# Two instruction orders of a cross-attention and feed-forward kernel: value products behind the scores, and the last scores ahead of other products

## Chip, cores and metric

One core of a Trainium2 chip runs the whole program. The metric is the device time of one execution in microseconds (us), as the median over runs. Five engines work side by side and meet through semaphores only: TensorE (PE, with its weight loads shown apart as PEld), VectorE (DVE), ScalarE (ACT), GpSimd (POOL) and SyncE (SP), which here issues the DMAs.

## What is computed

`x` and the context are 64 x 64 tokens of 128 features, 4096 rows of each.

```
x = x + attention(layernorm(x), ctx)      # 16 heads of 8, 64 x 64 scores per batch entry
    q = n @ Wq.T + bq;  k, v = split(ctx @ Wkv.T + bkv)
    q = rms_norm(q) * q_gamma;  k = rms_norm(k) * k_gamma      # over the 8 of a head
    out = softmax(q @ k.T / sqrt(8)) @ v
x = x + ffn(layernorm(x))                 # 128 -> 512 -> 128
    h = round_to_1/256(n @ w1 + b1)
    h = round_to_1/256(piecewise_linear_gelu(h))
    y = round_to_1/256(h @ w2 + b2)
```

## The kernel before

**Steps.** The 4096 rows are worked in 16 steps of 256 rows for the attention (step numbers s from 0 to 15), and then in 8 groups of 512 rows for the feed-forward part. Every engine has its own list of instructions, written out by hand in the order in which it runs them; nothing moves at run time, and an engine that meets a wait stands still with all that is behind it. So the order of the work is set by four hand-written functions `step(i)`, one for each of PE, ACT, DVE and POOL, run for i from 1 to 13 (DVE and POOL to 12), and by a hand-written list behind each loop, the passage from the attention to the feed-forward part.

**One step's data, in the order of its life.** On PE `transpose_in(s)` turns the normalised x and the context (L1109, L1117). ACT copies them out of PSUM (`copy_in`, L550). PE's `project(s)` then makes five products: bias and k (L1102, L1140), q (L1145), q once more with weights into which the two gammas are folded (L1151), and v (L1155). From the first q and from k ACT takes squares (`square`, L555), DVE sums them by head (`mean_square`, L788), and ACT makes the rate 1/rms as exp(-ln/2) (`rms`, L562 and L568). DVE multiplies the folded q and k by that rate (`normalise`, L795), writes the upper halves as 16-bit numbers (`highs`, L804) and adds the bias to v (`bias_v`, L818). POOL writes the lower halves (`lows`, L442). SP then issues two DMA transposes of these parts (L323), into one of two buffers `partsT`. PE's `scores(s)` reads them (L1174), in four banks; ACT takes the exponentials of each bank (`exps(s, i)`, L579); PE multiplies them by v (`times_v`, L1192; both halves of a step are called `pv` in the passage); ACT copies the result (`copy_outT`, L573), PE turns it back (`out_back`, L1202), and DVE divides by the sums (`heads_out`, L828 and L830). POOL adds this to x (`residual`, L449), and DVE takes the second layer norm (L770, L782).

**Which steps meet.** In PE's `step(i)` the scores are those of step i-1, `transpose_in` and `project` those of i+2, and `times_v` and `out_back` those of i-2. So step s is projected at the end of PE's step s-2, and its scores open PE's step s+1: its parts have PE's steps s-1 and s to be made and turned in.

**Two waits that the passage meets.** The exponentials of a step overwrite a buffer that the step two before it used, so they wait until its `pv` is done:

```
                wait(act, "scores_ready", 4 * s + i + 1)
                if s < STEPS - 1:
                    wait(act, "pv_done", s - 1)
```

and `normalise(s)` reads the folded q that `project` makes last but one, so it waits for the last product of `project`, v:

```
                wait(dve, "rms_ready", s + 1)
                wait(dve, "v_proj", s + 1)
```

**The passage.** For the last step the k part is turned on PE, not by a DMA (L1343, copied by ACT at L707). The first group's first half of the hidden layer is made by two products `hidden_first(1)` and `hidden_first(0)` (L1328) into banks of PSUM that the attention no longer needs; DVE rounds it (`round_first(0)`, L976). The other half is `hidden(0, 1)` (L1289), into a score bank, which waits for the last exponential. From there each half group ("unit") passes ACT (two table look-ups, L662 and L670), DVE (`f_rise` L993, `f_slope` L1001, `f_round` L1007, `f_split` L986) and POOL (L513), and PE's `down` (L1305). DVE's list in the passage is: `heads_out(12)`, `round_first(0)`, `f_split(0, 0)`, second norms of steps 12 and 11, a copy of the second group's input (L1047), a copy of step 13's attention output (L1050), second norm of step 12, `round_first(1)`, `f_split(0, 1)`, then the units with `f_rise(0, 0)` first.

## Time and profile before

| | us |
|---|---|
| median of 3 runs | 182.57 (182.35 to 182.78) |
| the profiled execution's own time | 183.72 |
| its span, first to last instruction | 181.9 |

| engine | busy us | share of the span |
|---|---|---|
| PE | 159.9 | 88% |
| PEld | 123.2 | 68% |
| DVE | 153.7 | 85% |
| ACT | 132.5 | 73% |
| POOL | 103.3 | 57% |

The profiled execution took 1.15 us more than the median of the runs, and 1.8 us of it lie outside the span. Shares of the whole span say little here, since the program has a loop, a passage and a second loop with different limits; the rows below are taken from each by itself. A row of the time line gives start, duration, engine, source line, operation, output and input, how many instructions were merged, and in brackets how long the engine stood idle before it and what ended that; "issue" means that the engine waited for nothing that the profile shows.

### The profile page before, as it was taken

The numbers are of one execution on the slowest core, as the hardware profiler recorded it, in microseconds if no ns is written. First come the engines' busy times: TensorE is split into PE (matmuls) and PEld (weight loads), VectorE is DVE, ScalarE is ACT, GpSimd is POOL, SyncE is SP. The second block draws the span as 40 slices with busy tenths as digits, with TensorE's granted clock in tenths as the row PEclk, the third lists the DMA queues.
The fourth block names the chain that finished last, engine by engine and source line by source line (L and its number), as shares of the span: only waits on it lengthen the run. The fifth ranks groups of instructions, "written<-read, shape, count | busy, mean of one in ns | idle before, by whom it ended". The sixth has DMA issues, their size and how long they took to land.

```text
span 181.9 us, 7413 instructions
## 1 busy us (share of the span) xinstructions
PE 159.9 (88%) x3025; PEld 123.2 (68%) x3025; DVE 153.7 (85%) x302; ACT 132.5 (73%) x219; POOL 103.3 (57%) x137
## 2 busy tenths in 40 slices
PE   7999889979998799979999997599979899995672
PEld 3586678868887688868866644477656666564662
DVE  6667976887997879968877999998999999999891
ACT  3437677867777578768788889767888889889411
POOL 7477846764776537674614208865575565555810
PEclk9999999999999999999999999999999999999999
DMA  4463899999579999994994000002010201021004
GB/s 127 129 178 81 185 144 186 154 166 157 119 157 131 147 146 125 121 118 91 91 119 92 4 0 5 4 0 58 0 58 0 63 0 58 0 61 41 17 0 115
DMA packets 46941, 15.68 MB, mean 86 GB/s; under 512 B 33624, under 2 KB 46777, under 8 KB 46907
## 3 DMA queue, kind: packets, MB, share of 16 engines
q1 hardware_dynamic: 46612, 15.00, 49.2%
q8 instruction: 24, 0.39, 1.0%
q10 hardware_dynamic: 294, 0.20, 0.4%
q14 instruction: 11, 0.08, 0.2%
HBM read 4.97 MB, written 2.10 MB: 39 GB/s over the span
## 4 chain that ended last, share of the span: by engine, by line
PE 52%; issue 13%; DVE 13%; ACT 9%; POOL 6%; DMA 4%; SPq 1%; POOLq 0%; DVEq 0%; ACTq 0%
PE banks_p L1305 8%; PE banks_p L1192 8%; PE banks_s L1289 7%; PE banks_s L1174 5%; DVE banks_p L993 4%; PE banks_p L1202 4%; PE banks_p L1155 4%; PE banks_p L1151 3%; ACT probs L579 3%; PE banks_p L1140 3%; PE banks_p L1145 3%; DMA partsT<-parts 2%; PE banks_p L1109 2%; PE banks_p L1102 2%; ACT hz L654 2%
## 5 line engine op out<-in xcount | busy, mean ns | idle before, releaser
L513 POOL TENSOR_TENSOR y_raw<-g_lo,y_raw 128x1024 f32<-128x1024 f32 x15 | 35.5, 2368 | 21.5 <-DVE split L986 20.6
L579 ACT ACTIVATE probs<-banks_s 128x512 f32<-128x512 f32 x64 | 36.4, 609 | 3.8 <-PE banks_s L1174 3.6
L1305 PEld LDWEIGHTS banks_p<-w,act_q 128*128 128x128 f32 x224 | 26.7, 192 | 6.0 <-DVE act_q L1007 5.3
L1305 PE MATMUL banks_p<-w,act_q 128*128 128x128 f32 x224 | 27.9, 278 | 1.6 <-DVE act_q L1007 1.6
L1289 PE MATMUL banks_s<-x2T,w 128*128 128x512 f32 x60 | 28.2, 596 | 0.3 <-ACT probs L579 0.3
L449 POOL TENSOR_TENSOR x_all<-x_all,attn 128x256 f32<-128x256 f32 x16 | 12.5, 783 | 23.2 <-DVE attn L830 22.5
L1192 PE MATMUL banks_p<-probs,v_blk 128*32 128x64 f32 x1024 | 18.4, 221 | 6.0 <-issue 3.8
L442 POOL TENSOR_TENSOR parts<-qk_hat,parts 128x512 f16<-128x512 f32 x15 | 17.4, 1159 | 10.9 <-DVE parts L804 10.9
L662 ACT ACTIVATE g_lo<-split,gelu_low_at 128x1024 f32<-128x1024 int16 x16 | 18.4, 1148 | 4.5 <-DVE split L986 4.5
L1192 PEld LDWEIGHTS banks_p<-probs,v_blk 128*32 128x32 f32 x1024 | 15.5, 110 | 9.0 <-issue 6.7
L993 DVE TENSOR_TENSOR banks_p<-banks_p,g_lo 128x1024 f32<-128x1024 f32 x16 | 19.6, 1227 | 0.9 <-ACT banks_p L670 0.5
L788 DVE TENSOR_REDUCE ms<-qk_sq 128x64 f32<-128x512 f32 x16 | 11.0, 685 | 10.9 <-ACT qk_sq L555 10.5
L1001 DVE SCALAR_TENSOR_TENSOR y_raw<-banks_p,split 128x1024 f32<-128x1024 f32 x16 | 19.6, 1223 | 0.5
L670 ACT ACTIVATE banks_p<-split,gelu_high_at 128x1024 f32<-128x1024 int16 x16 | 17.9, 1118 | 2.4 <-DVE y_raw L1001 2.4
L1289 PEld LDWEIGHTS banks_s<-x2T,w 128*128 128x128 f32 x60 | 10.3, 191 | 8.2 <-issue 8.1
L654 ACT ACTIVATE hz<-banks_s,round_c 128x1024 f32<-128x1024 f32 x14 | 15.4, 1101 | 0.0
L562 ACT ACTIVATE ms_ln<-ms,rms_eps 128x68 f32<-128x68 f32 (+2 forms) x16 | 5.6, 351 | 12.2 <-DVE ms L788 12.2
L1174 PEld LDWEIGHTS banks_s<-partsT 32*64 32x64 f16 x1024 | 11.4, 105 | 4.0 <-issue 2.6
L1174 PE MATMUL banks_s<-partsT 32*64 32x64 f16 x1024 | 13.4, 196 | 0.6 <-DMA partsT<-parts 0.4
L818 DVE TENSOR_TENSOR v_blk<-banks_p,bv_rep 64x256 f32<-64x256 f32 x32 | 13.4, 417 | 0.5
L573 ACT ACTIVATE outT<-banks_p 128x512 f32<-128x512 f32 x15 | 9.3, 617 | 5.6 <-PE banks_p L1192 5.6
L795 DVE TENSOR_TENSOR qk_hat<-banks_p,rms_inv 128x512 f32<-128x512 f32 x16 | 10.9, 682 | 1.8 <-ACT rms_inv L568 1.8
(125 smaller groups left out, 329.6 us busy)
## 6 DMA issues: line engine op xcount, KB each, us to landing
x_all<-in_x_dram SPq DMA_DIRECT2D x16, 128.0 KB, 3.5
c_in<-in_ctx_dram SPq DMA_DIRECT2D x16, 128.0 KB
out_dram<-x_all SPq DMA_DIRECT2D x7, 256.0 KB, 2.3
w<-in_L_ffn_w_dram SPq DMA_DIRECT2D x2, 256.0 KB, 3.8
partsT<-parts SPq DMA_TRANSPOSE x31, 4.5
out_dram<-x_all SPq DMA_DIRECT2D x2, 128.0 KB, 1.9
wkv_raw<-in_L_xattn_Wkv_dram ACTq DMA_DIRECT2D x1, 128.0 KB, 2.6
wq_raw<-in_L_xattn_Wq_dram ACTq DMA_DIRECT2D x1, 64.0 KB, 2.7
```

Of the source, the lines that this page charges most:

```text
L442: g.tensor_tensor(low_slot[s % 2], qk_hat[:].rearrange("p w t (h d) -> p w (t h) d", d=DH), high_slots[s % 2][:, :, :, 0, :], ALU.subtract ...
L513: g.tensor_tensor(y_raw[u][:], g_lo[n % 3][:], y_raw[u][:], ALU.add).then_inc(S[f"gelu{u}_done"], 1)
L579: a.activation(probs_of(s)[i][:].rearrange("p t g n -> p (t g n)"), bank_s(i), ACT.Exp).then_inc(S["probs_ready"], 1)
L654: a.activation(hz[u][:], banks_s[u][:], ACT.Identity, bias=round_c[:]).then_inc(S["hz_ready"], 1)
L662: a.activation(g_lo[n % 3][:], segment(u), ACT.Gelu, bias=gelu_low_at[:], scale=SEG / FIX).then_inc(S["glo_ready"], 1)
L670: a.activation(g_hi, segment(u), ACT.Gelu, bias=gelu_high_at[:], scale=SEG / FIX).then_inc(S["ghi_ready"], 1)
L993: v.tensor_tensor(g_hi, g_hi, g_lo[n % 3][:], ALU.subtract).then_inc(S["rise_ready"], 1)
L1001: v.scalar_tensor_tensor(y_raw[u][:], g_hi, 1.0 / (SEG << SHIFT), fraction(u), ALU.mult, ALU.mult).then_inc(S["slope_done"], 1)
L1174: last = t_.matmul(bank_s(i)[64 * half:64 * half + 64, c0:c0 + 64], partsT[s % 2][rg, 1, t, k, cols], partsT[s % 2][rg, 0, t, k, cols], st ...
L1192: last = t_.matmul(bank_o[ROWS * i:ROWS * i + ROWS, c0:c0 + 64], v_blk[s % VB][:, 2 * t + b, 2 * i + gg, :, :].rearrange("p h e -> p (h e) ...
L1289: last = t_.matmul(banks_s[u][:, GTOK * c:GTOK * (c + 1)], w1[:, f0:f0 + P], x2T[gr % 2][:], start=True, stop=True)
L1305: last = t_.matmul(out, act_q[u][:, c, P * t:P * t + P], w2[:, CH // UNITS * u + c, :], start=False, stop=(u == UNITS - 1 and t == GT - 1 ...
```

## The change

It has two parts. **In the loop** `project` is cut in two. `project_qk(i+2)` (bias, k, first q) stays where it was, behind `times_v`. `project_gv` (folded q and v) moves past the end of the step: it is run as `project_gv(i+1)` in the next step, right behind that step's scores. On ACT the two activations of `rms` move in the same way, from the end of a step to the place behind the first exponential of the next, and `copy_in`, `copy_outT` and `square` shift by one place each. DVE's, POOL's and SP's lists keep their order. **In the passage** the last three steps' scores move ahead of the products that stood before them, and the last scores are made bank by bank with both halves of a bank together (`scores_last`); `hidden_first(1)` and `hidden_first(0)` move behind scores 14 and scores 15; the copy of step 13's attention output moves from DVE (L1050) to ACT.

ACT's step and ACT's list in the passage:

```diff
             def step(i):
-                if runs(i - 1, STEPS):
+                if i > 1:
                     exps(i - 1, 0)
-                    exps(i - 1, 1)
-                if runs(i + 2, STEPS):
-                    copy_in(i + 2)
-                if runs(i - 1, STEPS):
-                    exps(i - 1, 2)
+                    rms(i + 1)
+                else:
+                    rms(i + 1)
+                    exps(i - 1, 0)
+                exps(i - 1, 1)
+                exps(i - 1, 2)
+                copy_in(i + 2)
+                exps(i - 1, 3)
                 if runs(i - 2, STEPS):
                     copy_outT(i - 2)
-                if runs(i - 1, STEPS):
-                    exps(i - 1, 3)
-                if runs(i + 2, STEPS):
-                    square(i + 2)
-                if runs(i + 2, STEPS):
-                    rms(i + 2)
+                square(i + 2)
...
+            for i in range(2):
+                exps(STEPS - 3, i)
             copy_x2(0)
-            for i in range(4):
+            for i in range(2, 4):
                 exps(STEPS - 3, i)
...
+            for i in range(2):
+                exps(STEPS - 2, i)
             copy_outT(STEPS - 4)
-            for s in range(STEPS - 2, STEPS):
-                for i in range(4):
-                    exps(s, i)
+            for i in range(2, 4):
+                exps(STEPS - 2, i)
+            for i in range(4):
+                exps(STEPS - 1, i)
             a.preload_act_table(ACT.Gelu)
             gelu_low(0, 0)
             gelu_high(0, 0)
+            copy_outT(STEPS - 3)
             gelu_low(0, 1)
```

DVE's list in the passage:

```diff
-            dve.wait_ge(S["pv_done"], STEPS - 2)
-            dve.wait_ge(S["out_back"], STEPS - 3)
-            v.tensor_copy(outT[:].rearrange("p t g n -> p (t g n)"), bank_o).then_inc(S["outT_copied"], 1)
             norm_x2(STEPS - 4)
```

PE's step and PE's list in the passage:

```diff
             def step(i):
+                if i == 1:
+                    project_gv(i + 1)
                 for t in range(2):
-                    if runs(i - 1, STEPS):
-                        scores(i - 1, t)
-                if runs(i + 2, STEPS):
-                    transpose_in(i + 2)
+                    scores(i - 1, t)
+                if i > 1:
+                    project_gv(i + 1)
+                transpose_in(i + 2)
                 for t in range(2):
                     if runs(i - 2, STEPS):
                         times_v(i - 2, t)
-                if runs(i + 2, STEPS):
-                    project(i + 2)
+                project_qk(i + 2)
                 if runs(i - 2, STEPS):
                     out_back(i - 2)
...
-            transpose_x2(0)
+            project_gv(STEPS - 1)
             for t in range(2):
                 scores(STEPS - 3, t)
+            transpose_x2(0)
...
-            hidden_first(1)
             pe.wait_ge(S["lo_ready"], STEPS)
...
-            pv(STEPS - 4)
             for t in range(2):
                 scores(STEPS - 2, t)
+            pv(STEPS - 4)
+            hidden_first(1)
             out_back(STEPS - 4)
+            scores_last()
             pe.wait_ge(S["v_evac"], 2 * STEPS)
             hidden_first(0).then_inc(S["h_proj"], 1)
-            for t in range(2):
-                scores(STEPS - 1, t)
-            pv(STEPS - 3)
             transpose_x2(1)
             hidden(0, 1)
+            pv(STEPS - 3)
+            hidden(1, 0)
             out_back(STEPS - 3)
-            hidden(1, 0)
             hidden(1, 1)
```

PE in one step of the loop, before:

```order
L1174 MATMUL banks_s<-partsT 64x64 x64
L1109 MATMUL banks_p<-ident,c_in 128x128 x2
L1117 MATMUL banks_p<-ident,xn 128x128 x2
L1192 MATMUL banks_p<-probs,v_blk 32x64 x32
L1102 MATMUL banks_p<-b_parts,pick 128x256
L1140 MATMUL banks_p<-wkT,xcT 128x128 x2
L1145 MATMUL banks_p<-wqT,xcT 128x128 x2
L1151 MATMUL banks_p<-wqgT,xcT 128x128 x2
L1155 MATMUL banks_p<-wvT,xcT 64x64 x8
L1202 MATMUL banks_p<-ident,outT 128x128 x4
```

and now (lines 1155 and 1159 are the folded q and v of the step ahead, line 1210 is `times_v`, line 1220 `out_back`):

```order
L1176 MATMUL banks_s<-partsT 64x64 x64
L1155 MATMUL banks_p<-wqgT,xcT 128x128 x2
L1159 MATMUL banks_p<-wvT,xcT 64x64 x8
L1110 MATMUL banks_p<-ident,c_in 128x128 x2
L1118 MATMUL banks_p<-ident,xn 128x128 x2
L1210 MATMUL banks_p<-probs,v_blk 32x64 x32
L1103 MATMUL banks_p<-b_parts,pick 128x256
L1141 MATMUL banks_p<-wkT,xcT 128x128 x2
L1146 MATMUL banks_p<-wqT,xcT 128x128 x2
L1220 MATMUL banks_p<-ident,outT 128x128 x4
```

The 10 products of `project_gv` have moved out of the stretch between `times_v` and the next scores, into the stretch between the scores and `times_v`.

ACT in one step of the loop, before:

```order
L579 ACTIVATE probs<-banks_s 128x512 x2
L550 ACTIVATE xcT<-banks_p 128x512
L579 ACTIVATE probs<-banks_s 128x512
L573 ACTIVATE outT<-banks_p 128x512
L579 ACTIVATE probs<-banks_s 128x512
L555 ACTIVATE qk_sq<-banks_p 128x512
L562 ACTIVATE ms_ln<-ms,rms_eps 128x68
L568 ACTIVATE rms_inv<-ms_ln 128x68
```

and now:

```order
L579 ACTIVATE probs<-banks_s 128x512
L562 ACTIVATE ms_ln<-ms,rms_eps 128x68
L568 ACTIVATE rms_inv<-ms_ln 128x68
L579 ACTIVATE probs<-banks_s 128x512 x2
L550 ACTIVATE xcT<-banks_p 128x512
L579 ACTIVATE probs<-banks_s 128x512
L573 ACTIVATE outT<-banks_p 128x512
L555 ACTIVATE qk_sq<-banks_p 128x512
```

The rate (lines 562 and 568) now stands behind the first exponential of the next step, and `copy_in` (line 550) behind the third exponential and no longer behind the second.

PE in the passage, from behind the last `out_back` of the loop, before:

```order
L1276 MATMUL banks_p<-ident,xn_all 128x128 x4
L1174 MATMUL banks_s<-partsT 64x64 x64
L1328 MATMUL banks_p<-x2T,w 128x512
L1343 MATMUL banks_p<-ident,parts 128x128 x8
L1192 MATMUL banks_p<-probs,v_blk 32x64 x32
L1174 MATMUL banks_s<-partsT 64x64 x64
L1202 MATMUL banks_p<-ident,outT 128x128 x4
L1328 MATMUL banks_p<-x2T,w 128x512
L1174 MATMUL banks_s<-partsT 64x64 x64
L1192 MATMUL banks_p<-probs,v_blk 32x64 x32
L1276 MATMUL banks_p<-ident,xn_all 128x128 x4
L1289 MATMUL banks_s<-x2T,w 128x512 x2
```

and now (line 1295 is `transpose_x2`, 1347 `hidden_first`, 1362 the turn of k, 1308 `hidden`):

```order
L1155 MATMUL banks_p<-wqgT,xcT 128x128 x2
L1159 MATMUL banks_p<-wvT,xcT 64x64 x8
L1176 MATMUL banks_s<-partsT 64x64 x64
L1295 MATMUL banks_p<-ident,xn_all 128x128 x4
L1362 MATMUL banks_p<-ident,parts 128x128 x8
L1176 MATMUL banks_s<-partsT 64x64 x64
L1210 MATMUL banks_p<-probs,v_blk 32x64 x32
L1347 MATMUL banks_p<-x2T,w 128x512
L1220 MATMUL banks_p<-ident,outT 128x128 x4
L1176 MATMUL banks_s<-partsT 64x64 x64
L1347 MATMUL banks_p<-x2T,w 128x512
L1295 MATMUL banks_p<-ident,xn_all 128x128 x4
```

The three rows of scores have moved up; both rows of `hidden_first` have moved down, the second from ahead of the last scores to behind them; `pv(12)`, the first row of line 1210, now follows scores 14 where it stood ahead of them.

## Rows read from the trace of the kernel before

**Rows 1.** Busy time by stretch, feed-forward part: us, then PE, PEld, DVE, ACT, POOL, clock, DMA, GB/s

```profile
106.67:173.00 66.33, 57.24 (x444) 40.54 (x443) 63.44 (x82) 54.60 (x58) 40.57 (x24) 1.00 0.09 25
```

**Rows 2.** Time line of PE, one step of the loop without a gap

```profile
47.92 0.81 PE L1174 MATMUL banks_s<-partsT 32*64 32x64 f16 x64
...
48.66 0.44 PE L1109 MATMUL banks_p<-ident,c_in 128*128 128x128 f32 x2
...
49.26 1.10 PE L1192 MATMUL banks_p<-probs,v_blk 128*32 128x64 f32 x64
...
50.29 0.28 PE L1102 MATMUL banks_p<-b_parts,pick 128*128 128x256 f16 x1
...
51.30 0.61 PE L1151 MATMUL banks_p<-wqgT,xcT 128*128 128x128 f32 x4
...
52.46 0.66 PE L1202 MATMUL banks_p<-ident,outT 128*128 128x128 f32 x4
...
53.04 0.81 PE L1174 MATMUL banks_s<-partsT 32*64 32x64 f16 x64
```

**Rows 3.** Groups of PE instructions by line, ten steps of the loop

```profile
L1192 PE MATMUL banks_p<-probs,v_blk 128*32 128x64 f32 x640 | 11.8, 221 | 3.8 <-issue 3.8
```

**Rows 4.** Busy time by stretch, between the ends of neighbouring gaps of PE

```profile
39.81:57.35 17.54, 16.88 (x508) 14.63 (x507) 15.00 (x36) 14.16 (x30) 11.23 (x20) 1.00 0.86 142
57.35:62.41 5.06, 3.81 (x127) 3.09 (x128) 4.01 (x9) 2.68 (x6) 2.88 (x5) 1.00 1.13 164
62.41:79.48 17.07, 15.78 (x508) 13.64 (x507) 14.65 (x35) 12.66 (x27) 10.86 (x19) 1.00 0.93 128
```

**Rows 5.** DMA queues of the page: packets, MB, share of 16 engines

```profile
q8 instruction: 24, 0.39, 1.0%
```

**Rows 6.** Time line of PE, starts of scores 2 and of scores 12

```profile
31.00 0.38 PE L1174 MATMUL banks_s<-partsT 32*64 32x64 f16 x30
...
87.72 0.46 PE L1174 MATMUL banks_s<-partsT 32*64 32x64 f16 x34
```

**Rows 7.** Time line, from the rate of one step to its DMA transposes

```profile
48.12 0.26 ACT L568 ACTIVATE rms_inv<-ms_ln 128x68 f32<-128x68 f32 x1
...
48.55 1.08 ACT L579 ACTIVATE probs<-banks_s 128x512 f32<-128x512 f32 x2 [0.17 <-PE banks_s L1174]
...
48.80 0.68 DVE L795 TENSOR_TENSOR qk_hat<-banks_p,rms_inv 128x512 f32<-128x512 f32 x1
...
51.64 2.63 SPq L323 DMA_TRANSPOSE partsT<-parts  x2
```

**Rows 8.** DMA transposes of the attention parts (line 323), issue to landing

```profile
DMA to landing us min/median/max: 3.1/4.5/5.2
```

**Rows 9.** Time line of the passage, DVE, PE and ACT

```profile
93.33 0.69 DVE L795 TENSOR_TENSOR qk_hat<-banks_p,rms_inv 128x512 f32<-128x512 f32 x1 [0.71 <-ACT rms_inv L568]
...
95.53 0.62 PE L1343 MATMUL banks_p<-ident,parts 128*128 128x128 f16 x8 [0.31 <-DVE parts L965]
...
97.37 0.81 PE L1174 MATMUL banks_s<-partsT 32*64 32x64 f16 x64
...
98.00 2.06 ACT L579 ACTIVATE probs<-banks_s 128x512 f32<-128x512 f32 x4
...
98.65 1.02 PE L1328 MATMUL banks_p<-x2T,w 128*128 128x512 f32 x2
...
99.71 1.23 DVE L976 TENSOR_SCALAR hz<-banks_p 128x1024 f32<-128x1024 f32 x1
...
100.59 2.06 ACT L579 ACTIVATE probs<-banks_s 128x512 f32<-128x512 f32 x4 [0.53 <-PE banks_s L1174]
...
103.19 0.68 DVE L1050 COPY outT<-banks_p 128x512 f32<-128x512 f32 x1
...
104.80 1.22 DVE L976 TENSOR_SCALAR hz<-banks_s 128x1024 f32<-128x1024 f32 x1 [0.42 <-PE banks_s L1289]
...
106.67 1.22 DVE L993 TENSOR_TENSOR banks_p<-banks_p,g_lo 128x1024 f32<-128x1024 f32 x1
```

More of the change, by code:

```diff
@@ L1146, in project, with project_gv @@
                 last.then_inc(S["qk_proj"], 1)
+            def project_gv(s):
                 if s == 0:
@@ L1157, in project, with scores_bank @@
                 last.then_inc(S["v_proj"], 1)
+            def project(s):
+                project_qk(s)
+                project_gv(s)
+            def scores_bank(s, t, i):
+                if t == 0:
+                    wait(pe, "probs_ready", 4 * s + i - 3)
+                rg = slice(ROWS * i, ROWS * i + ROWS)
+                for k in range(KT):
+                    half, gg = k % 2, k // 2
+                    for b in range(2):
+                        cols, c0 = slice(64 * b, 64 * b + 64), (2 * t + gg) * P + 64 * b
+                        last = t_.matmul(bank_s(i)[64 * half:64 * half + 64, c0:c0 + 64],
+                                         partsT[s % 2][rg, 1, t, k, cols], partsT[s % 2][rg, 0, t, k, cols],
+                                         start=True, stop=True, tile_position=(ROWS * i, 64 * half))
+                if t == 1:
+                    last.then_inc(S["scores_ready"], 1)
@@ L1159, in scores @@
             def scores(s, t):
-                if s < STEPS - 1:
+                if t == 0:
                     wait(pe, f"parts_t{s % 2}", 32 * (s // 2 + 1))
-                else:
-                    pe.wait_ge(S[f"parts_t{s % 2}"], 32 * (s // 2) + 16)
-                    pe.wait_ge(S["k_copied"], 1)
                 for i in range(4):
-                    if t == 0:
-                        wait(pe, "probs_ready", 4 * s + i - 3)
-                    rg = slice(ROWS * i, ROWS * i + ROWS)
-                    for k in range(KT):
-                        half, gg = k % 2, k // 2
-                        for b in range(2):
-                            cols, c0 = slice(64 * b, 64 * b + 64), (2 * t + gg) * P + 64 * b
-                            last = t_.matmul(bank_s(i)[64 * half:64 * half + 64, c0:c0 + 64],
-                                             partsT[s % 2][rg, 1, t, k, cols], partsT[s % 2][rg, 0, t, k, cols],
-                                             start=True, stop=True, tile_position=(ROWS * i, 64 * half))
-                    if t == 1:
-                        last.then_inc(S["scores_ready"], 1)
+                    scores_bank(s, t, i)
@@ L1180, in times_v, with scores_last @@
+            def scores_last():
+                s = STEPS - 1
+                pe.wait_ge(S[f"parts_t{s % 2}"], 32 * (s // 2) + 16)
+                pe.wait_ge(S["k_copied"], 1)
+                for i in range(4):
+                    for t in range(2):
+                        scores_bank(s, t, i)
             def times_v(s, t):
@@ L1262, in _ @@
             spread_w1_row(1)
-            project(2)
+            project_qk(2)
             for i in range(1, STEPS - 2):
```

4 lines of the change are left out of this document (2 added, 2 removed).

## Prediction

> **What bounds the kernel now.** I read the stages first, then the waits of each engine, then the time line. Three stretches matter.
>
> The feed-forward part, from 106.67 us on, is DVE's: 63.44 of 66.33 us busy [rows 1]. A delay of its first unit therefore reaches the end nearly whole, and the first unit's start is what the passage is judged by.
>
> The loop is PE's. A step without a gap has its products close together, from one scores to the next in 5.12 us [rows 2]. But scores 2 to scores 12 took 56.72 us [rows 6], against 10 x 5.12 = 51.2. The other 5.5 us are four gaps of PE, 3.8 us of them in `times_v` and put down to "issue" [rows 3], and the restart around them. They end at 39.81, 57.35, 62.41 and 79.48, and between these ends PE ran 508 + 507 = 1015 instructions, then 127 + 128 = 255, then 1015 again, four times 255 [rows 4]. One queue moved 24 packets of instructions, 0.39 MB, 16 KB each [rows 5]; PE has 3025 matmuls and as many weight loads, 6050 / 24 = 252 for a packet. So a gap ends where a new packet of some 255 instructions begins: PE waits for its own code. The packet from 57.35 to 62.41 took 5.06 us [rows 4], while a step has 330 instructions and 5.12 us, so 255 of them want 4.0 us on average. Supply and demand are about equal, and a gap opens where a packet is run off fast.
>
> The third bound lies close behind PE: from DVE's `normalise` at 48.80 to the issue of the DMA transposes at 51.64 are 2.84 us [rows 7], two issues take 2.63, and a transpose lands 4.5 us after its issue (3.1 to 5.2) [rows 8]: from first issue to the second landing 1.3 + 4.5 = 5.8, between 4.4 and 6.5. That is in time for the scores only just.
>
> **The change, part by part: the loop.** No product is added or removed, so a full-speed step stays at 5.12 us. Let T be the start of PE's scores in a step.
>
> 1. *Folded q and v behind the scores.* They issue for 51.30 to 52.46 = 1.16 us [rows 2], now from T + 0.74 to T + 1.90. The last result comes at about T + 1.97. `normalise` needs v, so it can start at about T + 2.0; before it started at 48.80 - 47.92 = T + 0.88 [rows 2, 7]. It is 1.14 us later.
> 2. *The rate behind one exponential.* The first exponential starts 0.63 behind the scores, each issues for 0.48, and the rate's two small activations, the second 0.26 long, may take 0.65 (an estimate), so it is ready at about T + 1.8 [rows 7]: hidden under v. `copy_in` goes out at about T + 2.6 and is needed at T + 3.5, `copy_outT` at T + 3.6 against T + 4.5: nothing waits for them, and this half of the edit costs nothing while v is the later. If v came early, the rate would bind 0.2 us sooner.
> 3. *The transposes.* SP has no shorter way: it waits for POOL's lower halves, which wait for DVE. The issue moves from T + 3.72 to T + 4.86, and with 5.8 the parts land at T + 10.66. Two full-speed steps are 10.24. So two steps without a gap now wait 0.42 us (0 to 1.1 by the ends of rows 8), which before had 0.7 in hand. With a gap of about 1.3 in the pair it costs nothing. Four of ten steps have a gap, so some three pairs pay: 3 x 0.42 = +1.3 if the gaps stay.
> 4. *The gaps.* The densest 255 instructions before were the scores, the transposes and nearly all of `times_v`: some 2.3 us of full-speed work [rows 2]. Now 40 sparser ones stand between, and the same stretch takes 3.1 us. But the sparse work behind `times_v` shrinks by as much, so there are two fairly dense stretches where there was one. Deep gaps become shallower and more of them: I take 5.5 to 3.8, -1.7, with ends 0 (all stay) and -5.5 (all go).
>
> Sum of the loop: +1.3 - 1.7 = -0.4 us. Ends: 0 + 1.3 = +1.3 with every gap kept; and -3.4 with none, since the transposes' 10.66 for two steps then set 53.3 in place of 56.72.
>
> **The passage.** I hold scores 12 at 87.72 [rows 6] and count on.
>
> - Transposes of step 14: 87.72 + 10.66 = 98.38. PE itself would be ready at 97.2: the loop ends at 87.72 + 5.12, `normalise(15)` follows v at +1.6 = 94.4, and 2.82 us later k is turned (93.33 to 95.53 + 0.62) [rows 9]. So scores 14 start at 98.4, where they started at 97.37 [rows 9]: +1.0. The landing is what is late.
> - The exponentials of step 14 overwrite what `pv(12)` reads, and wait for it. It stood ahead of scores 14; now it follows: 98.4 + 0.74 + 1.10 = 100.24, against 98.00 before [rows 2, 9]. ACT cannot use the earlier scores.
> - ACT makes two exponentials, then the copy of step 12's output, from about 101.25 to 101.9. `out_back(12)` waits for it, and behind it in PE's queue stand the last scores and `hidden_first(0)`; `hidden_first(1)` has run under the wait. 101.9 + 0.58 (`out_back`) + 0.74 (scores) + 1.06 (98.65 to 99.71 [rows 9]) = 104.3.
> - `round_first(0)` starts then, not at 99.71: +4.6. DVE has no other work meanwhile, for its list is fixed.
> - From there to the first rise DVE took 106.67 - 99.71 = 6.96. The copy that goes to ACT was 0.60 of it, and the 0.42 wait for `hidden(0, 1)` [rows 9] is covered, since that product ends at about 106.6 and DVE comes to it at 108.2. 104.3 + 5.94 = 110.2 against 106.67: **+3.6 us**. The copy on ACT falls where ACT waits for DVE, and costs nothing.
>
> Ends: landing after 4.4 makes PE the limit at 97.2, +2.4; after 6.5, +4.3. The feed-forward part repeats itself from there.
>
> **Sum.** -0.4 + 3.6 = +3.2. The profiled execution's 183.72 becomes 186.9; it was 1.15 over the median of its runs, so on the median 182.57 + 3.2 = **185.8 us**.
>
> **The rivals.**
>
> *A. The gaps close and the loop pays for the passage.* If the sparse products between the two dense runs give the packets time, all four gaps go. The loop then runs between PE's pace, 51.2, and the transposes', 53.3: -4.4 in the middle, and 182.57 - 4.4 + 3.6 = 181.8, faster. It decides once more than 3.6 of the 5.5 us go. For it: every gap stands in or next to the dense run. Against: demand and supply are equal on average, which no order changes.
>
> *B. DVE makes up for the late start.* If the first unit is set by ACT and not by DVE's list, the last exponential counts: it ended at 100.59 + 2.06 = 102.65 [rows 9], and now the scores end at 103.2 and four banks are done by about 104.6, +1.9. Then 182.57 + 1.9 - 0.4 = 184.1. Against it: DVE's list from `round_first(0)` had one wait of 0.42 in 6.96 us.
>
> *C. The gaps do not depend on the order.* Then they stay, the transposes add 1.3, and 182.57 + 3.6 + 1.3 = 187.5. For it: the packet is fetched while other DMAs run, so its delay may be the queues' and not the order's. The Trainium skill, "Runtime: NRT & Kernel Launch", section "Instruction fetch mechanics", says that code comes in 16 KiB blocks of 256 instructions and that the fetch is hidden, as instructions are dispatched more slowly than they are filled in. By that rule no order of PE would win or lose at the blocks, and this rival would hold. The block size agrees with the 255 and 1015 above; the gaps that end there speak against "hidden".
>
> **Chances.** Forecast 0.54, A 0.17, B 0.15, C 0.14. A measurement of this kernel tells about 0.2% (0.37 us) from no change. A gives 0.13 faster and 0.04 within 0.2%; B's lower end (a landing at 4.4 and half the gaps gone) gives 0.03 within; all else is slower, 0.80. For 8 in 10 the range leaves out A's faster part below and the worst of C above, with landings at 6.5: 182.2 to 187.7. The forecast's own range is 184.6 to 187.2.
>
> **What would show it.** In the new profile: `normalise` starting 2.0 behind its step's scores and the transposes 4.9 behind; waits of scores for the DMA of some tenths in steps without a gap; gaps of PE still 255 instructions or a multiple apart, shorter and more in number; scores 14 waiting for a DMA, the first exponential of step 14 right behind `pv(12)`; DVE idle ahead of `round_first(0)` by over 1 us, and `f_rise(0, 0)` some 3 us later. I am wrong if scores 2 to scores 12 take under 53 us, if `round_first(0)` starts within 2 us of its old place, or if DVE's share behind the first rise falls so that the end does not follow it.

## The result and the profile after

The changed kernel takes 190.0 us (median of four runs, 188.26 to 190.86) against 182.56 us (182.35 to 182.78): a ratio of 1.0396, 95% interval 1.0315 to 1.0476. **4% slower**, and 2.3 us over the top of the predicted range. The profiled execution is the fastest of the four, 188.26 us with a span of 186.5. Here and below a median and a range are over all runs of a kernel, while a ratio with its interval compares only those runs of both kernels that lie within 1.5% of the fastest of their kernel.

Its span is 4.6 us longer than the one of before. The scores on PE's time line and the first rise on DVE's (`f_rise(0, 0)`, with which the feed-forward part gets going) cut it into the stretches of [rows 6, 9]; "scores 12" is the start of the scores of step 12:

```profile
...
30.34 0.77 PE L1176 MATMUL banks_s<-partsT 32*64 32x64 f16 x61
...
87.22 0.75 PE L1176 MATMUL banks_s<-partsT 32*64 32x64 f16 x60
88.48 0.25 PE L1176 MATMUL banks_s<-partsT 32*64 32x64 f16 x4 [0.51 <-issue]
...
111.22 1.23 DVE L997 TENSOR_TENSOR banks_p<-banks_p,g_lo 128x1024 f32<-128x1024 f32 x1
...
```

Scores 2 to scores 12 take 87.22 - 30.34 = 56.88 us, 0.16 more than before. From scores 12 to the first rise it is 24.00 against 18.95, **+5.05**. Ahead of scores 2 it is 0.66 less, and the feed-forward part takes 75.3 us in both. So in this execution the passage is all of the loss.

Within the ten steps the products stand as planned. The groups by line, PE and then DVE, say what ended idle time:

```profile
...
L1210 PE MATMUL banks_p<-probs,v_blk 128*32 128x64 f32 x640 | 11.8, 221 | 1.6 <-issue 1.5
L1176 PE MATMUL banks_s<-partsT 32*64 32x64 f16 x640 | 8.5, 196 | 1.9 <-DMA partsT<-parts 1.3 <-issue 0.6
...
L799 DVE TENSOR_TENSOR qk_hat<-banks_p,rms_inv 128x512 f32<-128x512 f32 x10 | 6.9, 692 | 3.2 <-PE banks_p L1159 3.1
...
```

The "issue" gaps of the products with v are 1.5 us where [rows 3] had 3.8 (2.1 against 4.5 over all of PE's lines); scores now wait 1.3 us for the DMA transposes, and `normalise` 3.1 us for the v product. PE was busy for 53.37 us of the ten steps, 1.13 more than before. One step without a gap, scores 10 on PE, `normalise` on DVE, the next transposes on SP's queue:

```profile
...
76.90 0.81 PE L1176 MATMUL banks_s<-partsT 32*64 32x64 f16 x64
...
79.07 0.69 DVE L799 TENSOR_TENSOR qk_hat<-banks_p,rms_inv 128x512 f32<-128x512 f32 x1
...
81.88 1.24 SPq L323 DMA_TRANSPOSE partsT<-parts  x1
...
```

The passage, PE and then DVE (before: [rows 9]):

```profile
...
97.07 0.61 PE L1362 MATMUL banks_p<-ident,parts 128*128 128x128 f16 x8 [1.52 <-DVE parts L969]
...
98.48 0.81 PE L1176 MATMUL banks_s<-partsT 32*64 32x64 f16 x64 [0.81 <-DMA partsT<-parts]
99.23 1.52 PE L1210 MATMUL banks_p<-probs,v_blk 128*32 128x64 f32 x64
100.67 2.08 PE L1347 MATMUL banks_p<-x2T,w 128*128 128x512 f32 x2
102.54 0.90 PE L1220 MATMUL banks_p<-ident,outT 128*128 128x128 f32 x4
...
103.38 0.96 PE L1176 MATMUL banks_s<-partsT 32*64 32x64 f16 x64
104.26 1.13 PE L1347 MATMUL banks_p<-x2T,w 128*128 128x512 f32 x2
...
103.48 0.36 DVE L832 RECIPROCAL den_inv<-banks_p 128x32 f32<-128x32 f32 x1 [4.06 <-PE banks_p L1220]
...
105.43 1.23 DVE L980 TENSOR_SCALAR hz<-banks_p 128x1024 f32<-128x1024 f32 x1 [1.13 <-PE banks_p L1347]
...
```

Scores 14 wait for their transposes until 98.48. Then the products of step 12 with v take 1.52 us where [rows 2] shows 1.10, and `hidden_first(1)` 2.08 where the same product behind it (104.26) takes 1.13. The granted clock goes with it. In the table by windows, the first figure after POOL's pair is PE's clock (1.00 is 2.4 GHz, 0.50 is 1.2):

```profile
...
98.00:99.00 1.00, 0.52 (x55) 0.52 (x58) 0.94 (x3) 0.73 (x1) 0.46 (x1) 1.00 0.76 145
99.00:100.00 1.00, 1.00 (x75) 0.96 (x71) 0.42 (x2) 0.00 (x0) 0.91 (x2) 0.87 0.63 118
100.00:101.00 1.00, 1.00 (x29) 0.83 (x22) 0.00 (x0) 0.14 (x1) 0.02 (x1) 0.50 0.12 25
...
102.00:103.00 1.00, 1.00 (x4) 0.52 (x4) 0.00 (x0) 1.00 (x3) 0.00 (x0) 0.50 0.00 0
...
104.00:105.00 1.00, 1.00 (x28) 0.66 (x19) 0.30 (x1) 1.00 (x3) 0.62 (x1) 1.00 0.07 16
...
```

PE had just stood idle for 1.52 us ahead of the k turn and 0.81 ahead of scores 14, and does much of its next work at the lower level. In before's profile no low clock falls between scores 0 and the first rise.

### The profile page after: what moved, and what is told of

The parts are those of the page before. It is cut to its first block, busy times and chain, and to the rows that moved or that the text cites. A ratio compares the mean times of both kernels' runs of the same rounds, so it can differ in the third digit from the quotient of the medians.

```text
span 186.5 us, 7413 instructions
## 1 busy us (share of the span) xinstructions
PE 161.9 (87%) x3025; PEld 124.5 (67%) x3025; DVE 154.2 (83%) x301; ACT 133.5 (72%) x220; POOL 103.5 (56%) x137
## 3 DMA queue, kind: packets, MB, share of 16 engines
HBM read 4.97 MB, written 2.10 MB: 38 GB/s over the span
## 4 chain that ended last, share of the span: by engine, by line
PE 43%; DVE 17%; issue 14%; POOL 9%; DMA 7%; ACT 5%; SPq 2%; POOLq 0%; DVEq 0%; ACTq 0%
PE banks_p L1324 8%; DMA partsT<-parts 7%; PE banks_s L1308 6%; PE banks_p L1210 6%; PE banks_s L1176 5%; DVE banks_p L997 4%; PE banks_p L1159 3%; PE banks_p L1155 3%; POOL parts L442 3%; PE banks_p L1220 2%; SPq L323 2%; ACT hz L652 2%; ACT banks_p L668 2%; DVE act_q L1011 2%; PE banks_p L1141 2%
## 5 line engine op out<-in xcount | busy, mean ns | idle before, releaser
L513 POOL TENSOR_TENSOR y_raw<-g_lo,y_raw 128x1024 f32<-128x1024 f32 x15 | 35.5, 2369 | 21.5 <-DVE split L990 20.6
L579 ACT ACTIVATE probs<-banks_s 128x512 f32<-128x512 f32 x64 | 35.7, 594 | 9.6 <-PE banks_s L1176 7.4
L442 POOL TENSOR_TENSOR parts<-qk_hat,parts 128x512 f16<-128x512 f32 x15 | 17.4, 1162 | 18.3 <-DVE parts L808 18.3
L555 ACT ACTIVATE qk_sq<-banks_p 128x512 f32<-128x512 f32 x16 | 9.6, 597 | 8.6 <-PE banks_p L1146 8.6
L1103 PE MATMUL banks_p<-b_parts,pick 128*128 128x256 f16 (+1 forms) x22 | 6.9, 313 | 6.8 <-DVE act_q L1011 4.3
```

The lines of the kernel that those rows point to most:

```text
L442: g.tensor_tensor(low_slot[s % 2], qk_hat[:].rearrange("p w t (h d) -> p w (t h) d", d=DH), high_slots[s % 2][:, :, :, 0, :], ALU.subtract ...
L513: g.tensor_tensor(y_raw[u][:], g_lo[n % 3][:], y_raw[u][:], ALU.add).then_inc(S[f"gelu{u}_done"], 1)
L579: a.activation(probs_of(s)[i][:].rearrange("p t g n -> p (t g n)"), bank_s(i), ACT.Exp).then_inc(S["probs_ready"], 1)
```

## The experiments

Fourteen runs followed, two of them of the unedited kernels, in four groups, each group beside the kernel before on the same chip (medians there 180.91, 181.61, 182.62 and 182.80 us). The stages are read from each profile as above, in us:

| kernel | median | scores 0 at | 1 to 2 | 2 to 12 | 12 to first rise | rise to end |
|---|---|---|---|---|---|---|
| before, first profile | 182.56 | 20.89 | 5.22 | 56.72 | 18.95 | 75.27 |
| before, second (f2) | 181.30 | 21.12 | 5.41 | 55.96 | 18.94 | 75.31 |
| changed, first profile | 190.00 | 20.62 | 5.16 | 56.88 | 24.00 | 75.26 |
| changed, second (f1) | 191.12 | 21.19 | 6.64 | 58.16 | 24.43 | 75.68 |
| e1 new step, old passage | 187.62 | 21.05 | 6.64 | 57.14 | 20.90 | 75.27 |
| e2 old step, new passage | 184.07 | 19.14 | 5.22 | 56.38 | 20.97 | 75.24 |
| e3 `hidden_first(1)` early | 188.57 | 18.58 | 6.69 | 55.51 | 25.15 | 75.27 |
| e4 `pv(12)` early | 187.61 | 20.89 | 6.61 | 54.81 | 23.04 | 75.25 |
| f3 products of step 3 early | 187.77 | 18.95 | 5.24 | 55.47 | 23.56 | 75.25 |
| f4 passage filled | 188.70 | 18.63 | 7.02 | 56.27 | 22.90 | 75.68 |
| g1 f3 and f4 | 188.93 | 19.07 | 5.47 | 58.26 | 23.12 | 75.27 |
| g2 g1, `hidden_first(0)` early | 186.58 | 20.89 | 5.04 | 55.88 | 22.66 | 75.48 |
| g3 before, 64 instructions on | 183.71 | 20.97 | 5.54 | 56.95 | 20.52 | 75.24 |
| g4 before, lighter passage | 180.96 | 18.33 | 5.24 | 56.27 | 18.69 | 75.26 |
| h1 e1 and f3 | 184.56 | 18.60 | 4.94 | 57.88 | 20.67 | 75.62 |
| h2 before, products of step 3 late | 186.04 | 20.67 | 7.82 | 57.78 | 18.94 | 75.30 |

**e1 and e2: each half alone.** e1 is the changed kernel with the lists of PE, ACT and DVE in the passage put back as before; e2 is before with the passage part of the change's diff. e1 on PE, its core:

```diff
             project_gv(STEPS - 1)
+            transpose_x2(0)
             for t in range(2):
                 scores(STEPS - 3, t)
-            transpose_x2(0)
...
             last.then_inc(S["k_turned"], 1)
+            pv(STEPS - 4)
             for t in range(2):
                 scores(STEPS - 2, t)
-            pv(STEPS - 4)
...
```

> The new step with the passage of before (project_gv(15) put at its head). Theory P (the loss lies in the passage's order; the new loop costs nothing, its ten steps took 56.88 against 56.72 us in the two traces): only the later landing of step 14's transposes is left, scores 14 about 1 us later, 183.5 to 184.5 us. Rival L (the loop's gaps cost in most executions, which the one profiled run does not show, since it was the fastest of four): 185.5 to 188.

> The step of before with the new passage (without project_gv(15)). Theory P: scores 14 start at about 97, then pv(12), two exponentials, the copy, out_back, the last scores and hidden_first(0) follow one another; round_first(0) about 3 us and the first rise about 2.2 us later than before, with a drop of the granted clock another 1.2: 184.8 to 186.2. Rival L: the passage alone costs little, under 184.

e1 has the ratio 1.0308 (1.0205 to 1.0412), e2 1.017 (1.0073 to 1.0266). Both halves cost, the step more. Theory P missed for e1 and was 0.7 us too high for e2; e1's time fell into the range of its rival, which put the loss on the loop's gaps, but the stages name other places, both at the ends of the loop: scores 1 to scores 2 took 6.64 us, and scores 12 to the first rise 1.95 more than before. PE around scores 1 in e1, and the clock behind:

```profile
23.80 0.71 PE L1138 MATMUL banks_p<-wkT,xcT 128*128 128x128 f32 x4 [1.24 <-ACT xcT L550]
...
26.12 0.81 PE L1173 MATMUL banks_s<-partsT 32*64 32x64 f16 x64 [1.16 <-DMA partsT<-parts]
26.86 1.10 PE L1152 MATMUL banks_p<-wqgT,xcT 128*128 128x128 f32 x4
27.90 1.12 PE L1156 MATMUL banks_p<-wvT,xcT 128*64 128x64 f32 x16
```

```profile
28.00:30.00 2.00, 2.00 (x21) 1.55 (x21) 0.84 (x2) 0.84 (x2) 0.00 (x0) 0.50 0.70 151
```

In the first profile of the changed kernel PE waits 0.93 us for `copy_in` there and 0.36 for the transposes, and the clock stays at 1.00:

```profile
25.18 0.81 PE L1176 MATMUL banks_s<-partsT 32*64 32x64 f16 x64 [0.36 <-DMA partsT<-parts]
25.92 0.71 PE L1155 MATMUL banks_p<-wqgT,xcT 128*128 128x128 f32 x4
```

e1 has a second low stretch inside its ten steps, from 50.9 us on, behind a wait of 1.59 us ahead of scores 5. In its passage, and in that of e2, the clock stays up.

**e3 and e4: the order in the passage.** In the changed kernel `hidden_first(1)` goes ahead of the k turn (e3), or `pv(12)` ahead of scores 14 (e4).

```diff
             pe.wait_ge(S["x2_t_copied"], 1)
+            hidden_first(1)
             pe.wait_ge(S["lo_ready"], STEPS)
...
             pv(STEPS - 4)
-            hidden_first(1)
             out_back(STEPS - 4)
```

```diff
+            pv(STEPS - 4)
             for t in range(2):
                 scores(STEPS - 2, t)
-            pv(STEPS - 4)
             hidden_first(1)
```

> The change with hidden_first(1) ahead of the turn of k, where PE stands idle. Theory C (part of the passage's loss, about 1.3 us, is the granted clock of 0.50 from 100 to 103 us, which follows PE's idle stretch from 95.5 to 98.5): PE is busy for 1 us more of that stretch, the clock stays up, pv(12) takes 1.10 and out_back 0.66, 188.5 to 189.0. Rival (the order alone): hidden_first(1) ran under ACT's copy anyway, so nothing changes: 189.5 to 190.5.

> The change with pv(12) ahead of scores 14, as before. Theory P: the exponentials of step 14 no longer wait 2.1 us for pv(12); round_first(0) comes 1.5 to 2 us sooner, 187.8 to 188.5. If the clock falls because PE idles before scores 14, that fill takes the drop away too: 186.5 to 187.5. Rival (ACT's exponentials do not matter, hidden_first(0) behind the last scores does): within 0.5 of 190.

e3: 188.57 us, 1.044 (1.0345 to 1.0534), and its passage is the longest, 25.15 us, at a clock of 0.5 from 100.7 on: one product there did not keep it up. The time lies in the range of theory C, but by luck, since the clock fell all the same; beside the kernel before it is 7.7 us longer, as the changed kernel is (7.4). e4: 187.61 us (184.58 to 190.12), too scattered for a ratio; its passage is 0.96 shorter than the changed kernel's, where 1.5 to 2 were expected at `round_first(0)`, with a low clock again from 98.1, here behind the one wait of 1.52 us ahead of the k turn.

**f1 and f2: both kernels again.**

> The changed kernel, unedited, for a second profile and its time on the chip of the next runs. Theory (the clock): the changed order leaves TensorE thinly used at two places, ahead of scores 1 in the loop's first step and in the passage ahead of scores 14, and after them the granted clock falls to its lower level for a few us. Expected: scores 1 to scores 2 take 6.6 us in most executions (the four profiles of the new step so far show 5.2, 6.6, 6.7 and 6.6), scores 12 to the first rise 24 us, and a time 3.5 to 4.5% above the kernel before. Rival (the order alone): these places take what they took in the first profile whatever the clock does, 5.2 and 24.0 us.

> The kernel before, unedited, for a second profile of it. Theory: no low clock between scores 0 and the first rise, scores 2 to scores 12 between 56.3 and 56.8 us, scores 12 to the first rise between 18.5 and 19.0 us, and what differs from the first profile (20.9 us up to scores 0) lies ahead of the loop. Rival: the loop itself varies, and its ten steps then come out over 1 us off 56.72.

f1 takes 191.12 us, 1.051 (1.0438 to 1.0581); f2 181.30, 1.0006 (0.9959 to 1.0052). The second profile of the changed kernel has the long step behind scores 1 that its first did not show: PE waited 1.23 us for `copy_in` and 1.29 for the transposes, and the clock is low from 27.3 us on. f2 has no low clock up to the first rise, as expected; its ten steps, 55.96, lie 0.34 below the range given.

**f3 and f4: the clock, at either place.** f3 moves one step's products back; f4 fills PE's idle stretches of the passage.

```diff
-                if i == 1:
+                if i <= 2:
                     project_gv(i + 1)
                 for t in range(2):
                     scores(i - 1, t)
-                if i > 1:
+                if i > 2:
                     project_gv(i + 1)
```

```diff
+            def fill(widths):
+                for n in widths:
+                    t_.matmul(bank_qk[:, 0:n * P], warm_in[:], warm_in[:].unsqueeze(1).to_broadcast([P, n, P]), start=True, stop=True)
...
             pe.wait_ge(S["qk_normed"], STEPS)
+            fill((4, 2))
             pe.wait_ge(S["x2_t_copied"], 1)
...
             last.then_inc(S["k_turned"], 1)
+            fill((3,))
```

> The changed kernel with the folded q and v products of step 3 ahead of scores 1, where the order before has them, and every later step as changed. They fill 1.16 us in which TensorE waited ahead of scores 1. Theory (the clock): TensorE is then busy enough there, the granted clock stays up between 20 and 32 us, scores 1 to scores 2 take 5.2 us or a little less, and the median is 1 to 2 us below that of the changed kernel of this call. Rival (the order alone): a product moved from one side of scores 1 to the other changes nothing, scores 0 to scores 2 takes what it did (9.7 to 12.2 us), and the median stays within 0.5 us.

> The changed kernel with three products of a constant with itself, whose result nobody reads, into a bank that lies free: 768 columns ahead of the wait for the last low parts and 384 behind the k turn, where TensorE stood idle from 95.55 to 97.07 us and from 97.68 to 98.48 us. Theory (the clock): the granted clock stays up, the products of step 12 with v take 1.1 instead of 1.5 us and the hidden product behind them 1.0 instead of 2.1 us, scores 12 to the first rise fall from 24.0 to 22.5 to 23.0 us, and the median falls by 1.0 to 1.5 us. Rival (length alone): the stretch is bound by the chain of the last step's transposes and copies, the clock falls anyhow or doesn't matter, and the time stays within 0.4 us or rises by the 1.5 us or less of added work that doesn't fit the gaps.

f3: 187.77 (185.2 to 190.67), 3.35 below f1 (188.87 to 193.07) in the same group, ratio 1.0352 (1.029 to 1.0414); scores 1 start at 23.89 without a wait for the transposes, scores 1 to scores 2 take 5.24, and the clock stays up. f4: 188.70 (187.03 to 190.62), 2.4 below f1, ratio 1.039 (1.0314 to 1.0466). f3's interval lies clear of f1's, f4's overlaps it a little; the stages are plainer. f4's passage on PE's time line:

```profile
...
95.00 1.53 PE L1090 MATMUL banks_p<-warm_in 128*128 128x512 f32 x4
...
96.90 0.86 PE L1090 MATMUL banks_p<-warm_in 128*128 128x384 f32 x2
97.71 0.81 PE L1181 MATMUL banks_s<-partsT 32*64 32x64 f16 x64
98.45 1.10 PE L1215 MATMUL banks_p<-probs,v_blk 128*32 128x64 f32 x64
99.48 1.13 PE L1352 MATMUL banks_p<-x2T,w 128*128 128x512 f32 x2
...
```

and the windows over it, columns as above:

```profile
...
98.00:100.00 2.00, 2.00 (x117) 1.64 (x97) 0.83 (x3) 0.45 (x2) 0.92 (x2) 1.00 0.56 108
100.00:102.00 2.00, 1.30 (x12) 0.53 (x12) 0.00 (x0) 2.00 (x5) 0.00 (x0) 1.00 0.00 0
...
```

With work that nobody reads ahead of them, the products behind take 0.42 and 0.95 us less. The passage is 1.10 us shorter, 22.90; of that 0.72 lies behind the start of scores 14, and 0.38 ahead of it, where the clock was up in both kernels.

**g1 and g2: both cures, and one more product moved.** g1 has the edits of f3 and f4; g2 is g1 with

```diff
-            scores_last()
             pe.wait_ge(S["v_evac"], 2 * STEPS)
             hidden_first(0).then_inc(S["h_proj"], 1)
+            scores_last()
```

> The changed kernel with both cures of the call before together: the folded q and v products of step 3 ahead of scores 1, and the three products that nobody reads in the passage's idle stretches. Alone they lowered the median by 3.35 us (191.12 to 187.77) and by 2.4 us (to 188.70). Theory (the clock at two separate places): the gains add, the median lies 5 to 6 us below the changed kernel's, so at 185.0 to 186.1 us where the kernel before takes 181.6; scores 1 to scores 2 take 5.2 us, scores 12 to the first rise 22.5 to 23.0, with no low clock in either; what is left above the kernel before is the passage's own order, 3.5 to 4 us. Rival (one cause shared, or chance): the second cure adds less than 1 us to the better of the two.

> The kernel of the run before, with the hidden product of the first half (c = 0) moved from behind the last scores to ahead of them, where the order before has it. Theory (the passage's first rounding waits for this product and for nothing else): the rounding of VectorE starts 0.9 to 1.1 us earlier, the first rise 0.7 to 1.1 us earlier (the last step's exponentials and the table load behind them leave no more), scores 12 to the first rise 21.7 to 22.2 us, median 0.7 to 1.1 us lower. Rival (the exponentials of ScalarE set the end): the last scores come a product later, the exponentials with them, and the first rise comes when it did or up to 0.9 us later.

g1 missed by its median: 188.93, though both cured stages stayed cured (5.47 and 23.12 us). Its ten steps took 58.26, with a low clock from 48.9 us on, behind a wait of 1.56 us for the transposes ahead of scores 5. Its ratio, 1.0243, lies 2.7 points under f1's, where f3 and f4 gained 1.6 and 1.2; but the interval is wide (1.0135 to 1.0351). g2 takes 186.58 us, 1.0216 (1.0143 to 1.0289), which is not told apart from g1. In g2 `round_first(0)` starts 5.16 us behind scores 14 instead of 6.23 in f4, as expected, but the first rise gains only 0.2 to 0.5 us. ACT, PE and DVE of g2:

```profile
...
102.92 1.22 DVE L980 TENSOR_SCALAR hz<-banks_p 128x1024 f32<-128x1024 f32 x1
...
103.30 2.07 ACT L579 ACTIVATE probs<-banks_s 128x512 f32<-128x512 f32 x4 [1.01 <-PE banks_s L1181]
...
105.51 1.96 PE L1313 MATMUL banks_s<-x2T,w 128*128 128x512 f32 x4 [1.15 <-ACT probs L579]
...
107.50 1.22 DVE L980 TENSOR_SCALAR hz<-banks_s 128x1024 f32<-128x1024 f32 x1 [0.57 <-PE banks_s L1313]
...
```

The last exponentials now wait 1.01 us for scores 15, `hidden(0, 1)` for them, and `round_first(1)` 0.57 for that: the rival's wait takes over.

**g3: 64 instructions more at the start of before.** Two warming products become 18 small ones.

```diff
-            warm((4, 3))
+            for _ in range(18):
+                t_.matmul(bank_s(2)[0:8, 0:50], warm_in[:, 0:8], warm_in[:, 0:50], start=True, stop=True)
```

> The kernel before, whose two warming products at the very start are cut into 18 small ones: 72 instructions of TensorE in place of 8, and nothing else. Every later instruction stands 64 places further in TensorE's program. Theory (the stalls of 0.9 to 1.5 us in the ten steps fall where a block of 256 instructions ends): they stay at the same places of the program and so meet work that the kernel before does 64 instructions earlier, the scores in place of the products with v behind them; their number and sum in ten steps change with that, by up to 2 us either way. Rival (they belong to the instruction that shows them, through a wait that the trace doesn't name): they stay with the products with v and the folded products, and scores 2 to scores 12 takes 56.0 to 56.8 us as before.

The stalls did move. PE in g3:

```profile
...
35.84 0.38 PE L1141 MATMUL banks_p<-wkT,xcT 128*128 128x128 f32 x1 [1.64 <-issue]
...
70.25 0.66 PE L1203 MATMUL banks_p<-ident,outT 128*128 128x128 f32 x4 [1.13 <-issue]
...
74.87 0.38 PE L1193 MATMUL banks_p<-probs,v_blk 128*32 128x64 f32 x10 [1.72 <-issue]
...
```

They now stand in the k products, the transposes of `out_back` and the end of the products with v, and two of 0.90 and 0.52 us fall into the passage, which takes 20.52 us, 1.57 more, with no product added or moved there. From the second stall above to the third PE ran 253 instructions, from the third to the one of 0.90 us 1015, as between the gaps of [rows 4] (255 and 1015). The time is not told apart from before's (1.0026, 0.9972 to 1.008).

**g4: a lighter passage for before.** Last scores bank by bank, and `copy_outT(13)` on ACT, as in the change; `out_back(13)` behind `hidden(1, 0)`.

```diff
             gelu_high(0, 0)
+            copy_outT(STEPS - 3)
...
-            for t in range(2):
-                scores(STEPS - 1, t)
+            scores_last()
...
-            out_back(STEPS - 3)
             hidden(1, 0)
+            out_back(STEPS - 3)
```

> The kernel before with two pieces of the changed passage that move no product away from its place: the last step's scores bank by bank, and the copy of step 13's output on ScalarE behind the high half of the first unit instead of on VectorE (its transposes then stand behind the next hidden product). Theory: scores 15 hand over their first bank some 0.5 us earlier, the exponentials close up to those of step 14, VectorE saves the copy's 0.68 us and the wait of 0.42 us behind it, and scores 12 to the first rise takes 18.4 to 18.6 us in place of 18.95; the time falls by 0.2 to 0.3%, which the interval of a ratio may not resolve. Rival (the copy's new place holds up ScalarE): the low half of the second unit comes 0.6 us later, and the first rise or what follows it gives the gain back.

18.69 against 18.95 us in the stage, half of what was expected, and 0.9972 (0.9928 to 1.0016) in time: not resolved.

**h1 and h2: is it the ten steps or the loop's ends?** h1 is e1 with f3's edit. h2 is the kernel before, with one step's products late:

```diff
                 last.then_inc(S["qk_proj"], 1)
+                if s != 3:
+                    project_gv(s)
...
                         scores(i - 1, t)
+                if i == 2:
+                    project_gv(3)
```

> The new step with the passage of the kernel before, and with the folded q and v products of step 3 ahead of scores 1. Theory (the new step costs only at its two ends: 1.4 us and a low clock ahead of scores 2, cured here, and the product that it hands over to the passage, 2.0 us): the time lies 1.5 to 3 us (0.8 to 1.7%) above the kernel before, 3 to 5 us below the new step without the cure as it stood to the kernel before (6.7 us above); scores 1 to scores 2 5.2 us, the ten steps 55 to 58 us, scores 12 to the first rise 20.5 to 21.0 us. Rival (the ten steps cost as well, in most executions): it stays 4 us or more above the kernel before, with low clocks or stalls inside the ten steps.

> The kernel before, with the folded q and v products of step 3, and of that step alone, behind scores 1 instead of ahead of them. No product is added. Theory (the clock): TensorE then waits ahead of scores 1 for as long as the products took, the granted clock is at its lower level for 3.4 us somewhere between 24 and 32 us, scores 1 to scores 2 take 6.4 to 7.2 us instead of 5.2 to 5.4, and the median is 1 to 2 us (0.6 to 1.1%) above that of the kernel before. Rival (the order alone): scores 1 to scores 2 grow by the 1.16 us of the products and scores 0 to scores 1 shrink by as much, the clock stays, and the time within 0.5 us.

h1: 184.56, 1.013 (1.0063 to 1.0196), with scores 1 to scores 2 at 4.94 and no low clock up to the first rise: the theory's numbers, 1.8 points under e1. h2: 186.04, 1.0185 (1.0109 to 1.0261): **the folded products of one step, moved behind its scores, cost 3.2 us**, more than the 1 to 2 expected (ratio: 3.4 us). PE's time line in h2:

```profile
...
23.47 0.61 PE L1145 MATMUL banks_p<-wqT,xcT 128*128 128x128 f32 x4
25.64 0.93 PE L1179 MATMUL banks_s<-partsT 32*64 32x64 f16 x64 [1.55 <-DMA partsT<-parts]
26.49 1.22 PE L1156 MATMUL banks_p<-wqgT,xcT 128*128 128x128 f32 x4
27.64 1.12 PE L1160 MATMUL banks_p<-wvT,xcT 128*64 128x64 f32 x16
...
33.45 0.81 PE L1179 MATMUL banks_s<-partsT 32*64 32x64 f16 x64
...
```

and its windows of two us:

```profile
...
24.00:26.00 2.00, 0.45 (x41) 0.37 (x40) 1.02 (x2) 1.09 (x3) 0.52 (x2) 1.00 0.71 175
26.00:28.00 2.00, 2.00 (x48) 1.71 (x42) 0.00 (x0) 1.20 (x3) 0.00 (x0) 0.53 1.37 158
28.00:30.00 2.00, 2.00 (x44) 1.63 (x44) 1.10 (x2) 0.23 (x1) 0.00 (x0) 0.62 0.88 204
30.00:32.00 2.00, 2.00 (x68) 1.91 (x57) 1.04 (x3) 2.00 (x5) 1.47 (x3) 1.00 0.27 66
...
```

PE is busy for 0.45 of 2 us, waits 1.55 us for the transposes of step 1, and does what follows at 0.53 and 0.62 of its clock; the folded products take 1.22 us where the usual row is 0.61. Meanwhile DVE stands idle from 26 to 28. Two things add up in this stage, 2.4 to 2.6 us longer than before: the two kinds of product, 1.16 us at full clock, used to fill the wait ahead of scores 1 and now come on top behind it (scores 0 to scores 1 stays at 4.97, against 4.89 and 5.17 before); the other 1.2 to 1.4 us come with the low clock. The Trainium skill, "TensorE: Matmul & The Clock Gate", section "HAM oscillation — how this bites in real kernels", describes a loop whose waits for DMA let TensorE fall to the lower clock, so that the work behind each wait starts slow. This trace agrees in that order of events: 1.55 us of waiting, then 0.53. The waits drawn in that section are longer, some 3 to 5 us; in this kernel shorter ones came before the fall, and the measurement decides.

## Why the prediction missed

By its own steps:

- **`normalise` at T + 2.0, transposes issued at T + 4.86**: right. At scores 10 (76.90 us) `normalise` starts at T + 2.17, the next issue is at T + 4.98.
- **The loop's ten steps, -0.4 us**: right within their scatter, and in part by luck. It is +0.16 in the first pair of profiles; 56.6 us on average over ten profiles of the new step (54.8 to 58.3), 56.5 over the five of the old (56.0 to 57.0). The terms came out otherwise. PE's "issue" idle time shrank by 2.4 us in the first pair (3.7 to 5.1 us in all profiles of the old step, 0 to 3.2 in those of the new), where the sum had 1.7; the waits for DMA are 1.3 (0 to 4.0), as it had; and PE was busy 1.13 us longer, where it had nothing ("a full-speed step stays at 5.12"). In two of the ten, e1 and g1, such a wait is followed by a low clock.
- **The loop's first steps: no term at all.** This is the step that failed most. The sum began at scores 2 and held everything ahead of it unchanged. But the first step of the new order has lost a product that stood ahead of scores 1 and gains nothing for it, since scores 1 wait for DMA there anyway. Six of seven profiles without the early products show 6.6 to 7.8 us from scores 1 to scores 2, with a low clock; the nine others 4.9 to 5.5, without. In five of the six PE waits 0.97 to 1.56 us for the transposes ahead of scores 1, where the nine wait 0.82 us or less; in the sixth, f4, the clock fell already at 21.5 us, behind the wait of 1.24 us for `copy_in`, and what the lower clock lengthened filled the wait ahead of scores 1. The exception is the changed kernel's first profile, with its wait of 0.36 us, so the stage table of that one execution hides the loss. f3 and h2 show the cause from both sides, worth 2.9 to 3.4 us by their ratios. The stage itself shows 1.4 to 2.6 of them; where the rest goes is open (h2's ten steps took over 1 us more than before's).
- **The passage, +3.6 us**: mechanism right, size too small. Scores 14 wait for their transposes, the first exponential of step 14 follows `pv(12)`, and DVE waits ahead of `round_first(0)`, as said. That scores 14 start at 98.48 (98.4 said) is luck, since scores 12 came 0.5 us sooner than the sum held: from there it is 11.26 us where the sum had 10.66, with an "issue" gap of 0.51 inside scores 12 (88.48). `round_first(0)` starts 6.95 behind scores 14, where the sum had 5.9, in the low clock; f4, with the clock up, has 6.23. The first rise comes 5.79 behind that (5.94 said). Of the 1.45 us of excess, then, some 0.6 stand ahead of scores 14, and most of the rest goes with the low clock. The sum took every duration from rows at full clock, and had no price for idle time that it created itself. With the clock up the passage costs 22.90 - 18.95 = +3.95 (f4), which is what its two halves add up to, 1.95 (e1) and 2.02 (e2). In both of these the clock stays up; why it fell only where both stand together is open.
- **Rival C** gave 187.5, nearest of the rivals, but for another reason; the gaps did shrink, so it does not hold. Its rule from the Trainium skill, "Runtime: NRT & Kernel Launch", section "Instruction fetch mechanics", that block fetches are hidden, differs from the measurement, which decides: g3's stalls of 1.1 to 1.7 us moved to other products with the blocks. Rival A had its condition in e1 and e4, where 0 and 0.2 us of "issue" were left, but not its time: no profile of the new step has its ten steps under 54.8, where A had 51.2 to 53.3. Waits for DMA (3.2 and 1.6 us) had taken the place of the gaps. Rival B did not come about: from `round_first(0)` to the first rise DVE worked without a wait.

As a rough account by the ratios, each beside before: first steps +1.85% (h2) and the rest of the new step +1.3% (h1), together 3.15, where the new step as a whole has 3.08 (e1); the new passage +1.7% (e2). The sum is 4.85%, or 8.8 us; the two measurements of the whole are +3.96 and +5.1%. Whether the two cures add up, as g1's ratio suggests and its median denies, is not settled; the ten steps of the new order scatter over 3.5 us, against 1.0 for the old. Nor can a measurement of this kernel tell 0.2% from no change, as the prediction held: the kernel before alone ranged from 180.87 to 186.10 us in the last group.

A rival was left without a run of its own. In g3 two stalls moved into the passage and made it 1.57 us longer with no product moved there, so a part of what e1's passage lost may be its stall of 0.56 us inside scores 12, and not the order.

## What to carry to other kernels

When a product is moved out of a stretch, look at what that leaves its engine to do there: idle time that costs nothing by itself can be followed by a lower clock of TensorE, which lengthens the work behind it, and a sum made of full-clock rows does not see that. Look at the first and last pass of a loop apart from its steady pass, since a moved product is missing at one end and surplus at the other. And take a second profile before believing a stage table: here the one that lay at hand was the only one without the loss.

## What the runs showed of the hardware

- The granted clock fell to half behind pauses of TensorE that are short beside a step: 0.75 and 1.55 us ahead of scores 1 in h2, with two products between them; 1.52 and 0.81 us with the k turn between them in the changed kernel. The length of a pause does not decide alone: behind 1.97 us ahead of scores 8 in f1 and 1.72 us in g3 the clock stayed at 1.00.
- Kernels with the same work up to there reach scores 0 between 18.3 and 21.2 us after their start, in groups around 19 and 21: two profiles with the order of before differ by 2.8 us there (g4 18.33, f2 21.12). No run here shows why.
- PE's stalls put down to "issue" stand some 255 instructions or a multiple of that apart (253 to 255, and 1015), and moved to other products when 64 instructions were added at the program's start, which brought two of them into the passage some 90 us later.
